# Scan stage: skip product and gate moved from GpSimd to VectorE, the two additions moved to TensorE as identity products

### What is the reference?

```python
y_ssm = ssd_chunk_scan(x_in * dt[..., None], -dt, Bm, Cm, CHUNK)   # Y_diag + Y_off
Du = D[None, None, :, None] * x_in                                 # skip term
yf = (y_ssm + Du).reshape(b, L, D_INNER)
out = jnp.einsum('bld,ed->ble', yf * jax.nn.silu(z + z_bias), out_proj_w)   # gate
```

### What was edited?

The skip product `x * skip` becomes an instruction of VectorE, once per chunk, behind the sixth mask of the chunk before. The within products no longer open their PSUM bank: for each of its four column blocks, two products with the identity matrix (f32, 128 columns each) first write the skip term and the state term into `Yd`, and the within products add to them. The last operation of a chunk on VectorE, which added `Yd` to the state term, now multiplies `Yd` by the gate `z`. GpSimd keeps the causal masks alone; its skip product, addition and gate are gone.

```diff
@@ gpsimd
-                def skipped(c):
-                    x = xc[:, 0:XT, cols(c)]
-                    pool.wait_ge(t_done, c + 1)
-                    pool.wait_ge(skip_in, 16 * (c + 1))
-                    pool.tensor_tensor(x, x, skip, ALU.mult).then_inc(dx_ready, 1)
-                def gated(c):
-                    y = xc[:, XT:2 * XT, cols(c)]
-                    pool.wait_ge(comb, c + 1)
-                    pool.wait_ge(dx_ready, c + 1)
-                    pool.tensor_tensor(y, y, xc[:, 0:XT, cols(c)], ALU.add).then_inc(summed, 1)
-                    pool.wait_ge(summed, c + 1)
-                    pool.tensor_tensor(z[:, :, cols(c)], z[:, :, cols(c)], y, ALU.mult).then_inc(out_ready, 1)
-                causal(0)
-                skipped(0)
                 for c in range(NC):
-                    if c:
-                        gated(c - 1)
-                    if c + 1 < NC:
-                        causal(c + 1)
-                        skipped(c + 1)
-                gated(NC - 1)
+                    causal(c)
@@ vector
                 def combine(c):
                     dve.wait_ge(yo_used, c + 1)
                     dve.wait_ge(yd_done, 4 * c + 4)
-                    y = xc[:, XT:2 * XT, cols(c)]
-                    dve.tensor_tensor(y, y, Yd[:, :, :], ALU.add).then_inc(comb, 1)
+                    dve.tensor_tensor(z[:, :, cols(c)], z[:, :, cols(c)], Yd[:, :, :], ALU.mult).then_inc(comb, 1)
+                def skipped(c):
+                    x = xc[:, 0:XT, cols(c)]
+                    dve.wait_ge(t_done, c + 1)
+                    dve.wait_ge(skip_in, 16 * (c + 1))
+                    dve.tensor_tensor(x, x, skip, ALU.mult).then_inc(dx_ready, 1)
                 decayed(0)
+                skipped(0)
...
                         if s == 3 and c + 1 < NC:
                             decayed(c + 1)
+                        if s == 5 and c + 1 < NC:
+                            skipped(c + 1)
@@ tensor, within(pair, half)
                     if half == 0:
                         pe.wait_ge(m_ready, 2 * pair + 2)
-                        if c and m == 0:
-                            pe.wait_ge(comb, c)
+                        if m == 0:
+                            if c:
+                                pe.wait_ge(comb, c)
+                            pe.wait_ge(dx_ready, c + 1)
+                            pe.wait_ge(yo_used, c + 1)
+                        for part in (m, XT + m):
+                            pe.matmul(Yd[:, m, :], g.ident[:, :], xc[:, part, cols(c)], start=(part == m), stop=False,
+                                      skip_group_check=True)
...
                             mm = pe.matmul(Yd[32 * q:32 * q + 32, m, :], Xm[:, c % 2, w0:w0 + 32],
-                                           EX[n % ER][:, 4 * (q % 2) + j, :], start=(j == 0), stop=(j == 3),
+                                           EX[n % ER][:, 4 * (q % 2) + j, :], start=False, stop=(j == 3),
                                            skip_group_check=True)
```

More of the change, by code:

```diff
@@ L2057, in scan @@
         (own, zeroed, tb_done, t_done, xm_ready, xd_ready, bt_ready, cb_done, cb_copied, cbm_ready, st_done, s_scaled,
-         st_used, sn_ready, yo_done, yo_used, diff_done, exp_done, m_ready, yd_done, comb, dx_ready, summed,
-         out_ready) = [sem(n) for n in (
+         st_used, sn_ready, yo_done, yo_used, diff_done, exp_done, m_ready, yd_done, comb, dx_ready) = [sem(n) for n in (
              "own", "zeroed", "tb_done", "t_done", "xm_ready", "xd_ready", "bt_ready", "cb_done", "cb_copied", "cbm_ready",
              "st_done", "s_scaled", "st_used", "sn_ready", "yo_done", "yo_used", "diff_done", "exp_done", "m_ready",
-             "yd_done", "comb", "dx_ready", "summed", "out_ready")]
+             "yd_done", "comb", "dx_ready")]
         gain_in, skip_in = sem("gain_in"), sem("skip_in")
```

### Where does the old version spend its time?

The page is one execution under the profiler, slowest core; times in us unless marked ns, Lnnn a source line. Parts: engine busy times, 40 slices in busy tenths (PEclk is TensorE's granted clock), DMA queues, the critical chain, the costliest instruction groups (busy, mean ns, idle before and its releaser), DMA issues. The chain is left out here.

```text
span 1445.9 us, 23123 instructions
## 1 busy us (share of the span) xinstructions
PE 1200.4 (83%) x8647; PEld 724.8 (50%) x8648; DVE 773.8 (54%) x1423; ACT 596.5 (41%) x984; POOL 284.4 (20%) x403
## 2 busy tenths in 40 slices
PE   6965899572999999468895778777769999999998
PEld 5833566351555666223342444444447455555557
DVE  5764877335331111269698788888866931111114
ACT  2443788343311222164786666666634311111112
POOL 5620273051160000212000233333320000000000
PEclk9976999685899999778997999999989999999999
DMA  4768444307710111320300111111133200000001
GB/s 146 233 183 195 103 106 113 94 5 276 259 59 19 44 44 44 109 87 10 55 0 19 40 36 36 43 36 44 36 87 98 64 0 0 0 1 0 0 0 58
DMA packets 100340, 100.67 MB, mean 70 GB/s; under 512 B 27998, under 2 KB 81790, under 8 KB 100238
## 3 DMA queue, kind: packets, MB, share of 16 engines
q1 hardware_dynamic: 97166, 94.93, 22.9%
q0 software_dynamic: 3072, 4.36, 1.1%
HBM read 69.58 MB, written 29.28 MB: 68 GB/s over the span
## 5 line engine op out<-in xcount | busy, mean ns | idle before, releaser
L2184 DVE SCALAR_TENSOR_TENSOR y<-y,sc_CBm 128x1024 f32<-128x1024 f32 x86 | 125.7, 1478 | 33.6 <-ACT y L2246 33.3
L2705 ACT ACTIVATE tl_gelu<-tl_G 128x512 f32<-128x512 f32 x64 | 38.2, 597 | 248.1 <-PE tl_U L2756 248.1
L2281 PE MATMUL sc_D<-x 128*128 128x512 bf16 x256 | 77.2, 384 | 66.3 <-ACT y L2246 36.2
L2756 PE MATMUL tl_U<-tl_xT,tl_w1T 128*128 128x512 f32 x256 | 120.3, 592 | 0.0
L2756 PE MATMUL tl_G<-tl_xT,tl_w1T 128*128 128x512 f32 x256 | 120.3, 592 | 0.0
L1995 PE MATMUL si_B<-si_xnT,si_wT 128*128 128x512 f32 x256 | 115.4, 611 | 5.0 <-ACT ss_z L1926 4.4
L2558 DVE SCALAR_TENSOR_TENSOR ss_z<-tl_gelu,tl_U 128x512 f32<-128x512 f32 x32 | 22.0, 687 | 136.9 <-ACT tl_gelu L2705 136.9
L2246 ACT ACTIVATE y<-sc_D 128x1024 f32<-128x1024 f32 x86 | 85.3, 1036 | 7.3 <-PE sc_Yd L2326 7.1
L648 DVE TENSOR_REDUCE loc_nmax<-loc_psS 128x2 f32<-128x512 f32 (+1 forms) x128 | 79.6, 663 | 11.3 <-PE loc_psS L767 11.1
L1995 PEld LDWEIGHTS si_B<-si_xnT,si_wT 128*128 128x128 f32 x256 | 49.4, 196 | 71.7 <-issue 60.4
L1510 PE MATMUL ex_bank<-ex_wgu,ex_xnT 128*128 x184 | 82.9, 593 | 0.6 <-ACT ex_xnT L1395 0.6
(11 more groups left out here) (367 smaller groups left out, 2377.6 us busy)
## 6 DMA issues: line engine op xcount, KB each, us to landing
ex_wgu<-in_L_ffn_gate_up_proj SPq DMA_DIRECT2D x8, 1024.0 KB, 14.0
qst<-rest_qk SPq DMA_DIRECT2D x30, 256.0 KB, 4.5
kst<-rest_qk SPq DMA_DIRECT2D x30, 256.0 KB, 4.4
rest_qk<-proj_parts SPq DMA_DIRECT2D x24, 256.0 KB, 3.3
vall<-rest_v SPq DMA_DIRECT2D x4, 1088.0 KB, 8.8
rest_v<-proj_vrow SPq DMA_DIRECT2D x16, 256.0 KB, 2.2
ex_wd<-in_L_ffn_down_proj SPq DMA_DIRECT2D x8, 512.0 KB, 12.3
sc_gain<-rest_rep SPq DMA_DIRECT2D x16, 256.0 KB
```

Of the source, the lines that this page charges most:

```text
L2184: dve.scalar_tensor_tensor(out=EX[n % ER], in0=EX[n % ER], scalar=1.0, in1=CBm[:, u, s % 2, s // 2, :].unsqueeze(1).to_broadcast([P, GV, P ...
L2281: mm = pe.matmul(D0[n % 2][:, k, :], dl[:, c % 2, s, :], dm[:, n % DR, 4 * k:4 * k + 4, :], start=True, stop=True)
L2705: act.activation(gelu[:, n % 2, :], G[n % 2][:, :], ACT.Gelu_apprx_tanh).then_inc(gelu_ready, 1)
L2756: mm = pe.matmul(bank[:, :], w1T[:, i, c, j * P:(j + 1) * P], xT[:, q % 2, c, :], start=(c == 0), stop=(c == CT - 1))
```

### What were the times without the change?

| | before |
|---|---|
| median of 3 runs | 1451.25 us (1446.64 to 1452.29) |
| profiled execution, its own time | 1447.58 us |
| span of its trace | 1445.9 us |
| mean granted TensorE clock | 0.925 of full speed |
| PE / DVE / ACT / POOL busy over the span | 83% / 54% / 41% / 20% |
| the scan's masks, first to end of last `Yd` addition | 800.94 us to 1068.32 us |

### What was predicted before the run?

The scan was taken as bound by the chain mask, state update, exponential, difference, mask. About 1.3 us a chunk over 15 chunks (some 20 us) plus about 2.5 us at the end gave -22 us: 1429 us, between 1420 and 1442.

### Did it help?

The edit saved 1.5% of the run time.

The changed kernel takes 1427.03 us (1426.2 to 1430.79), against 1450.2 us before in the same runs: a ratio of 0.9848, 95% interval 0.9821 to 0.9875. The profiled execution took 1427.36 us; its span is 1425.7 us, 20.2 us shorter than before. Up to the scan the two traces agree to 0.4 us: the first mask starts at 800.94 us before and at 800.55 us after. The layer behind the scan starts its first matmul at 1075.14 us before and at 1054.00 us after, 21.1 us earlier. So the gain comes from the scan and its end; 0.9 us of it are lost again behind them. TensorE's granted clock does not bear on it: from 800 to 1045 us it is 1.00 of full speed (its 2.4 GHz level) in both traces.

The account below looks back on a forecast made before the run.

Parts of the forecast that it names:

- The two engines exclude each other: In the scan, VectorE and GpSimd exclude each other in SBUF access; masks take 2.11 and 2.19 us instead of 1.21.
- Exactly two masks a chunk run beside a GpSimd operation: In each steady scan chunk, only VectorE's first and fourth masks run beside an elementwise GpSimd operation, taking 2.11 and 2.19 us.
- The stretched masks stand in the chain: First and fourth masks are in the chunk's chain; removing the GpSimd operations shortens it by 0.90 + 0.98, about 1.9 us.
- The eight identity products: On TensorE, 0.18 us each, 1.4 us a chunk; those before the C·B product cost 0.4 to 0.7 us, most fill gaps.
- The skip product on VectorE costs nothing: About 0.68 us added late in each chunk, where VectorE afterwards idles 2.3 us; counted as nothing.
- The end gives 2.5 us: Behind the last VectorE operation, GpSimd's addition and gate (1.26 us each) drop out, saving about 2.5 us.
- The other side: Rival: TensorE limits the scan, stretched masks were slack; 16 times 2.1 less 2.5 us, about 1482 us; slower given 0.05.
- the fourth mask's term: The fourth mask of a chunk, 2.19 us beside GpSimd against 1.21 alone, shortens the chain by 0.98 us.

### Why was the prediction right?

The main cause of the gain is that GpSimd's elementwise instructions no longer stand beside VectorE's masks. With the three of them put back on data that nobody reads, and nothing else undone, the kernel took 1453.62 us, against 1427.03 us without them and about 1449 us before the change. In the kernel before, the first and the fourth mask of a chunk took 2.11 and 2.19 us where one with GpSimd idle takes 1.21; after the change all 128 average 1.22.

These rows of the kernel before, from the middle of the same chunk, bear on the first two steps: GpSimd's addition and gate, the decayed X on VectorE, and the fifth and sixth mask in one row.

```profile
906.72 1.27 POOL L2124 TENSOR_TENSOR ss_xc<-ss_xc 128x512 f32<-128x512 f32 x1 [5.42 <-DVE ss_xc L2174]
...
908.07 2.14 POOL L2126 TENSOR_TENSOR ss_z<-ss_z,ss_xc 128x512 f32<-128x512 f32 x1
...
909.00 0.68 DVE L2148 TENSOR_TENSOR sc_Xd<-sc_W,ss_decT 128x512 f32<-128x512 f32 x1
...
909.60 2.94 DVE L2184 SCALAR_TENSOR_TENSOR sc_exm<-sc_exm,sc_CBm 128x1024 f32<-128x1024 f32 x2
```

The steps of the prediction, one by one:

- *The two engines exclude each other.* Right, and now more exact. Before the change the skip product of GpSimd ran from 900.03 to 901.30 us; the first mask, started at 900.28, ended at 902.39, 1.09 us after GpSimd was done, nearly the 1.21 us it needs alone. The fourth, started at 906.88, ended at 909.07, 1.08 us after the addition. So a mask was held, not slowed. It went the other way too: the gate, started at 908.07 beside that mask, ended 1.14 us after it and took 2.14 us instead of 1.26. Memsets of 1.38 us in the same places, which only write, left the masks at 1.23 us and the kernel at 1432.85 us; the first mask is the clean case, since only there the memset began ahead of the mask. The Trainium skill, "SBUF — State Buffer", section "Who interferes with whom", says that a VectorE instruction with two SBUF inputs contends with a GpSimd instruction that reads SBUF and not with one that only writes it. The masks read two SBUF tensors; the two runs agree with both halves of that rule. The decayed X, with one input in SBUF and one in PSUM, ran beside the gate from 909.00 to 909.68 us and was not held: 0.68 us, as after the change (mean 683 ns).
- *Exactly two masks a chunk run beside a GpSimd operation.* Not quite: a third does. The fifth, started at 909.60 while the gate ran, took 1.69 us (in the view from 909.5 to 911.0 us, which shows it alone; it ended at 911.29, again 1.08 us after the gate). It cost nothing: the sixth mask waited for an exponential that ended at 911.28 in any case.
- *The stretched masks stand in the chain, 0.90 + 0.98 us a chunk.* The first was right: the time from the first to the fourth mask fell by 0.87 us, and with the GpSimd instruction beside the first mask alone put back, the chunk grew by 0.87 us and the kernel to 1441.64 us. The second was sized too high: the time from the fourth mask to the decay difference that TensorE forms in the middle of the chunk (the sixth of eight) fell by 0.71 us, not 0.98. When the exponentials came sooner, TensorE, busier by the identity products, became the one that came last there. With those products taken out this time is 0.96 us shorter than before the change, close to the 0.98 us forecast.
- *The eight identity products take 0.18 us each, 1.4 us a chunk, of which 0.4 to 0.7 us count and the rest falls in gaps.* The price of one was mis-sized: the 120 records it was divided by belong to 60 products, since an f32 product shows as two records. One product takes 39.1/128 = 0.31 us, a chunk's eight 2.4 us. The charge came out in the forecast range all the same, by luck: a product was dearer than forecast, but one pair of them, not two, lies between that sixth difference and the C·B product, and the time between these grew by 0.46 us. With the 0.25 us held back above, their whole cost is 0.72 us a chunk: without them the kernel took 1417.19 us. The other 1.7 us fill waits of TensorE.
- *The skip product on VectorE costs nothing.* The trace agrees, though no run took it alone: VectorE still idles 2.35 us for an exponential before the next first mask, as it did with 2.34 us before, and the stretch from the copy of C·B to that mask did not change (2.11 and 2.10 us).
- *The end gives 2.5 us.* Right: before, GpSimd finished 2.67 us after VectorE's last operation; after, VectorE is last.
- *The other side: TensorE is the real limit, the held masks are slack, 1482 us.* Not so: with the GpSimd instructions back beside the masks, and nothing else undone, the whole gain was gone, and TensorE's 2.4 us of new work a chunk cost 0.72 us of it.

The sum was 1.3 us for 15 chunks (20 us) and 2.5 us at the end. In the trace, fourteen chunks got shorter by 1.13 us each. The first chunk, which had no held mask before, got longer by 0.71 us (15.02 to 15.73 us; without the identity products it is 15.01). The last, which the sum had left out, got shorter by 2.9 us, the end gave 2.7 us, and the scan began 0.4 us earlier: 21.1 us together. So the mechanism was right, and that the total came so near is in part luck: the fourth mask's term, too large by 0.27 us a chunk, and the first chunk's loss are largely made up by the last chunk. (The medians of the runs differ by 23.2 us, the two profiled executions by 20.2 us.)

### What carries over to other kernels?

When two instructions of one form have two durations in a trace, look at what GpSimd does at the start of the long ones. Here an elementwise GpSimd instruction that reads SBUF held back a VectorE instruction with two SBUF inputs, and work left on the idle engine cost the busy one more (0.9 us a time) than doing the work there did (0.69 us). Judge such a stretch by the chain: 0.9 us on a mask for which the next exponential waits came back in full, chunk after chunk, while 0.5 us on a mask behind which an exponential was late anyway cost nothing. Work moved to a third engine is free only as far as that engine's waits reach; count it stretch by stretch, since a faster neighbour shrinks exactly those waits.

### What did the runs show of the hardware?

GpSimd memsets did not hold back the masks here: with 1.38 us of memset beside it the first mask took 1.23 us, where 1.27 us of elementwise product made it 2.11 us. The forecast spoke of an exclusion in SBUF access and did not tell reads from writes. The runs do not separate reading from other differences between a memset and a product; a GpSimd instruction that reads SBUF and differs from the memset in nothing else was not tried. The exclusion works both ways: a GpSimd gate started beside a running mask took 2.14 us instead of 1.26.
